# One shared bank for both softmax denominators, and two PSUM banks for the background work of attention

## What was changed

Head B's denominator is accumulated in row 65 of bank 4 by a matmul with 66 columns of weights (65 zeros, then a one), so that one reciprocal over two partitions gives both inverses, and two selecting weight matrices broadcast them. Bank 6 comes free: the plain projection writes bank 6 and the rotated one bank 7, the norms of Q and K and the V tiles use both banks, and the square for the norm is read from the finished Q or K in SBUF, no longer from the plain projection in PSUM.

```diff
+    selab = np.zeros((128, 256), BF)
+    selab[64, 0:128] = 1.0
+    selab[65, 128:256] = 1.0
+    d["selab"] = selab
...
-        dinv = ar_top("dinv", (65, 2 * QC), BF16)
+        dinv = ar_top("dinv", (66, QC), BF16)
...
-        zv_tok = vz4
+        vz5 = k.op("v", lambda e: e.memset(zv[:, 65:131], 0.0), inc="vec")
+        vz6 = k.op("v", lambda e: e.memset(zv[:, 131:132], 1.0), inc="vec")
+        zv_tok = vz6
...
                     wt0, sl0 = wtok[(mi0, c)]
-                    k.twait(k.takepr(7) + [wt0, last_xn, last_ln_act, old_tok])
+                    w = k.takepr(6) + [wt0, last_xn, last_ln_act, old_tok]
+                    if a:
+                        w += k.takepr(7) + [wtok[(mi0 + 1, c)][0]]
+                    k.twait(w)
                     wb0 = wsl[sl0]
                     for ccx in range(CC):
-                        tk = k.mmw(7, lambda e, ccx=ccx, q0=q0, wb0=wb0:
-                                   e.matmul(P[7][:], wb0[:, ccx * 128:ccx * 128 + 128],
+                        tk = k.mmw(6, lambda e, ccx=ccx, q0=q0, wb0=wb0:
+                                   e.matmul(P[6][:], wb0[:, ccx * 128:ccx * 128 + 128],
                                             sb["xn"][:, ccx * S + q0:ccx * S + q0 + QCA],
                                             start=(ccx == 0), stop=(ccx == CC - 1)),
                                    start=(ccx == 0), stop=(ccx == CC - 1), nowait=True)
                     wfree[sl0] = tk
-                    dst = (qsq_a if pair == 0 else ksq_a)[:, (qc % 2) * QCA:(qc % 2 + 1) * QCA]
-                    tsq = k.prd("s", 7, lambda e, dst=dst: e.square(dst, P[7][:]),
-                                waits=[prev_norm.get((pair, qc % 2))])
-                    prev_sq[(pair, qc % 2, c)] = tsq
                     dstQ = (QhF if pair == 0 else KhF)[:, (c % 2) * S:(c % 2) * S + S]
                     if a:
-                        t1 = k.prd("v", 7, lambda e, q0=q0: e.tensor_mul(
-                            rp1[:], P[7][:], csA[:, q0:q0 + QCA]),
-                            waits=[cst_tok, rope_prev[0], tsq])
                         wt1, sl1 = wtok[(mi0 + 1, c)]
-                        k.twait(k.takepr(7) + [wt1])
                         wb1 = wsl[sl1]
                         for ccx in range(CC):
                             tk = k.mmw(7, lambda e, ccx=ccx, q0=q0, wb1=wb1:
@@ -532,14 +538,22 @@
                                                 start=(ccx == 0), stop=(ccx == CC - 1)),
                                        start=(ccx == 0), stop=(ccx == CC - 1), nowait=True)
                         wfree[sl1] = tk
+                        t1 = k.prd("v", 6, lambda e, q0=q0: e.tensor_mul(
+                            rp1[:], P[6][:], csA[:, q0:q0 + QCA]),
+                            waits=[cst_tok, rope_prev[0]])
                         t2 = k.prd("v", 7, lambda e, q0=q0: e.tensor_mul(
                         tq = k.op("v", lambda e, q0=q0, dstQ=dstQ: e.tensor_add(
                             dstQ[:, q0:q0 + QCA], rp1[:], rp2[:]), waits=[t1, t2], inc="vec")
                         rope_prev[0] = tq
                     else:
-                        tq = k.prd("s", 7, lambda e, q0=q0, dstQ=dstQ: e.copy(
-                            dstQ[:, q0:q0 + QCA], P[7][:]), waits=[tsq])
+                        tq = k.prd("s", 6, lambda e, q0=q0, dstQ=dstQ: e.copy(
+                            dstQ[:, q0:q0 + QCA], P[6][:]))
+                    dst = (qsq_a if pair == 0 else ksq_a)[:, (qc % 2) * QCA:(qc % 2 + 1) * QCA]
+                    tsq = k.op("s", lambda e, dst=dst, dstQ=dstQ, q0=q0:
+                               e.square(dst, dstQ[:, q0:q0 + QCA]),
+                               waits=[tq, prev_norm.get((pair, qc % 2))], inc="act")
+                    prev_sq[(pair, qc % 2, c)] = tsq
                     info[("qk", qc, pair)] = tq
                 return f
...
-                        k.twait(k.takepr(7) + [prev_sq[(pair, qc % 2, c)]])
+                        bnk = 6 + pair
+                        k.twait(k.takepr(bnk) + [prev_sq[(pair, qc % 2, c)]])
...
-                            tn = k.mmw(7, lambda e, src_a=src_a, hh=hh:
-                                       e.matmul(P[7][32 * hh:32 * hh + 1, :],
+                            tn = k.mmw(bnk, lambda e, src_a=src_a, hh=hh, bnk=bnk:
+                                       e.matmul(P[bnk][32 * hh:32 * hh + 1, :],
...
-                        k.pw[7] = tn
+                        k.pw[bnk] = tn
...
-                            tr = k.prd("v", 7, lambda e, col=col, hh=hh:
+                            tr = k.prd("v", bnk, lambda e, col=col, hh=hh, bnk=bnk:
...
-                                                       P[7][32 * hh:32 * hh + 1, :],
+                                                       P[bnk][32 * hh:32 * hh + 1, :],
...
             def u_vt(tt):
                 def f():
                     wt_v, slot_v = wtok[(iv, c)]
-                    bnk = 7
+                    bnk = 6 + tt % 2
                     k.twait(k.takepr(bnk) + [wt_v, old_tok])
...
                     if first_d:
-                        w += k.takepr(4) + k.takepr(6) + [vt_done, zv_tok]
+                        w += k.takepr(4) + [vt_done, zv_tok]
...
-                    if (not a) or (pv_lo <= kt < pv_hi and pv_use is eb2):
-                        fa = k.mmw(4, lambda e, kt=kt, src=(pvA if not a else ebA),
-                                   st=first_d, sp=last_d:
+                    if not last_d:
+                        k.mmw(4, lambda e, dsrcB=dsrcB, st=first_d:
+                              e.matmul(P[4][0:66, 0:QC], zv[:, 66:132], dsrcB,
+                                       start=st, stop=False),
+                              start=first_d, stop=False, nowait=True, noinc=True)
+                    if (not a) or (in_pv and pv_use is eb2):
+                        fa = k.mmw(4, lambda e, kt=kt, src=(pvA if not a else ebA):
                                    e.matmul(P[4][0:65, 0:QC],
                                             VT[:, kt * 130:kt * 130 + 65],
-                                            src, start=st, stop=sp),
-                                   start=first_d, stop=last_d, nowait=True)
+                                            src, start=False, stop=False),
+                                   start=False, stop=False, nowait=True, noinc="force")
...
-                                       start=False, stop=False, nowait=True, noinc="force")
+                        k.mmw(4, lambda e, dsrcA=dsrcA:
+                              e.matmul(P[4][0:65, 0:QC], zv[:, 0:65], dsrcA,
+                                       start=False, stop=False),
+                              start=False, stop=False, nowait=True, noinc=True)
+                        fa = k.mmw(4, lambda e, kt=kt, pvA=pvA:
+                                   e.matmul(P[4][0:64, 0:QC],
+                                            VT[:, kt * 130:kt * 130 + 64],
+                                            pvA, start=False, stop=False),
+                                   start=False, stop=False, nowait=True, noinc="force")
                     else:
-                        fa = k.mmw(4, lambda e, dsrcA=dsrcA, st=first_d, sp=last_d:
+                        fa = k.mmw(4, lambda e, dsrcA=dsrcA:
                                    e.matmul(P[4][0:65, 0:QC], zv[:, 0:65], dsrcA,
-                                            start=st, stop=sp),
-                                   start=first_d, stop=last_d, nowait=True)
-                    fb = k.mmw(6, lambda e, dsrcB=dsrcB, st=first_d, sp=last_d:
-                               e.matmul(P[6][0:1, 0:QC], sb["ones_bf"][:, 0:1], dsrcB,
-                                        start=st, stop=sp),
-                               start=first_d, stop=last_d, nowait=True)
+                                            start=False, stop=False),
+                                   start=False, stop=False, nowait=True, noinc="force")
+                    if last_d:
+                        fa = k.mmw(4, lambda e, dsrcB=dsrcB:
+                                   e.matmul(P[4][0:66, 0:QC], zv[:, 66:132], dsrcB,
+                                            start=False, stop=True),
+                                   start=False, stop=True, nowait=True)
                     d_cnt[0] += 1
...
                     else:
-                        last_tok = fb
-                    if pv_use is eb2:
-                        econs[j % 2] = last_tok
-                    else:
-                        econs[j % 2] = last_tok
+                        last_tok = fa
+                    if last_d:
+                        k.pw[4] = last_tok
+                    econs[j % 2] = last_tok
+                    if pv_use is not eb2:
                         emcons[j % 2] = last_tok
                     del state[j]
...
-                    def _recipa(e, qc=qc, c=c):
+                    def _recipa(e):
```

(50 more changed lines are left out.)

## The computation

```python
# causal stage: the softmax runs over all keys, the mask is applied behind it
scores = einsum('bqhd,bkhd->bhqk', rope(q), rope(k)) / sqrt(d)
coefs = softmax(scores)
coefs = where(causal, coefs, 0.0)
out = einsum('bhqk,bkhd->bqhd', coefs, v).reshape(B, S, H) @ w_o.T
...
# windowed stage: j <= i and j >= i - 256
weights = softmax(Q @ K.T * scale + mask)
out = (weights @ V).reshape(B, T, D_MODEL) @ Wo.T
...
x = x + attn_a(layernorm(x)); x = x + ffn(layernorm(x))
x = x + attn_b(layernorm(x)); x = x + ffn(layernorm(x))
```

## Where the time went without the edit

| | us |
|---|---|
| time, median of 3 runs | 6533.0 |
| range of the runs | 6527.89 to 6702.48 |
| time of the profiled execution | 6527.89 |
| its span, core 6 | 6526.3 |
| TensorE busy in it | 4256.5 |
| VectorE busy in it | 2043.9 |
| ScalarE busy in it | 1200.0 |

### One profiled run, no edit

How to read it: one execution, slowest core, us unless ns; L and a number is a source line. 1 busy time by engine, 2 the same in 40 slices (tenths; PEclk the granted TensorE clock), 3 DMA queues, 4 the chain that set the end, 5 groups by cost and what they waited for, 6 DMA issues and landing times.

```text
span 6526.3 us, 50966 instructions; the slowest of 8 cores (6503.9 to 6526.3 us)
## 1 busy us (share of the span) xinstructions
PE 4256.5 (65%) x17749; PEld 1678.6 (26%) x18000; DVE 2043.9 (31%) x3179; ACT 1200.0 (18%) x1558; POOL 10.0 (0%) x23
## 2 busy tenths in 40 slices
PE   0001566666666673898989855656665568988988
PEld 0000222222222221343434322222222123333333
DVE  0003333433343335212121243554445522112121
ACT  0001043333333421101010111222222110101010
POOL 0000000000000000000000000000000000000000
PEclk9998788888888886999989876655555789999999
DMA  9995000000000000333433310000000023333334
GB/s 134 120 111 71 8 9 9 1 9 9 9 2 0 1 21 10 120 132 113 143 116 131 111 58 5 5 10 5 5 2 0 21 78 120 126 126 122 126 122 156
DMA packets 72788, 404.12 MB, mean 62 GB/s; under 512 B 8384, under 2 KB 8768, under 8 KB 44128
## 3 DMA queue, kind: packets, MB, share of 16 engines
q1 hardware_dynamic: 70192, 342.06, 14.9%
q0 software_dynamic: 2352, 58.79, 8.0%
HBM read 451.22 MB, written 67.11 MB: 79 GB/s over the span
## 4 chain that ended last, share of the span: by engine, by line
PE 58%; DVE 19%; another core or an unknown queue 8%; issue 6%; ACT 5%; DMA 2%; DVEq 0%; POOL 0%; ACTq 0%; SPq 0%; POOLq 0%
PE PPa L1094 8%; PE PPb L1101 7%; PE P L1142 7%; PE P L511 5%; PE P L1131 3%; PE P L615 3%; PE PPa L1058 3%; PE P L797 3%; ACT ebuf L715 3%; PE PPb L1065 3%; PE P L803 2%; DVE nacc L566 2%; PE P L530 2%; PE P L766 2%
## 5 line engine op out<-in xcount | busy, mean ns | idle before, releaser
L1094 PE MATMUL PPa<-xn,eg 128*128 128x512 bf16 x2040 | 578.1, 435 | 0.3 <-issue 0.2
L715 ACT ACTIVATE ebuf<-PPa,bias_sb 128x1024 bf16<-128x1024 f32 (+1 forms) x376 | 367.5, 977 | 915.9 <-PE PPa L700 913.1
L1101 PE MATMUL PPb<-xn,eg 128*128 128x512 bf16 x1972 | 515.0, 401 | 5.5 <-issue 1.5
L362 PE MATMUL PPa<-lnbf,ones_bf 128*128 128x512 bf16 x125 | 64.6, 517 | 637.9 <-ACT lnbf L352 622.5
L1108 DVE TENSOR_TENSOR t2b<-silu_t,PPb 128x512 bf16<-128x512 bf16 x256 | 175.8, 687 | 910.8 <-PE PPb L1101 906.8
L1142 PE MATMUL P<-hh,dw 128*128 128x512 bf16 x2004 | 449.5, 379 | 2.3
L715 ACT ACTIVATE ebuf<-PPb,bias_sb 128x1024 bf16<-128x1024 f32 (+1 forms) x376 | 367.0, 976 | 428.0 <-PE PPb L700 427.9
L511 PE MATMUL P<-xn,w 128*128 128x512 bf16 x979 | 333.5, 498 | 121.5 <-ACT Qh L541 37.7
L1106 ACT ACTIVATE silu_t<-PPa 128x512 bf16<-128x512 f32 x256 | 152.8, 597 | 1130.5 <-PE PPa L1094 1105.8
L615 PE MATMUL P<-w,xn 128*128 128x128 bf16 x2048 | 223.3, 276 | 131.8 <-DVE VT L623 130.7
L1101 PEld LDWEIGHTS PPb<-xn,eg 128*128 128x128 bf16 x2048 | 215.6, 105 | 292.8 <-issue 90.8
(11 more groups left out here) (151 smaller groups left out, 4300.9 us busy)
## 6 DMA issues: line engine op xcount, KB each, us to landing
eg<-expgu_bf SPq DMA_DIRECT2D x128, 1024.0 KB, 4.8
sgsu<-sgsu_bf SPq DMA_DIRECT2D x128, 512.0 KB, 3.5
dw<-dwcc_bf SPq DMA_DIRECT2D x64, 1024.0 KB, 5.8
sd<-sd_bf SPq DMA_DIRECT2D x64, 512.0 KB, 3.5
expgu_bf<-expgu POOLq DMA_DIRECT2D x4, 4096.0 KB, 420.4
x<-xin SPq DMA_DIRECT2D x8, 1024.0 KB, 130.1
sgsu_bf<-sgsu POOLq DMA_DIRECT2D x1, 8192.0 KB, 288.9
dwcc_bf<-dwcc POOLq DMA_DIRECT2D x1, 8192.0 KB, 552.3
```

The costliest lines, as they stand in the source:

```text
L715: e.activation(dst, src, AF.Exp, bias=bias_ap[:, 0:1], scale=0.125),
L1094: e.matmul(P[pp][:], eg_sl[sl][:, (h2 * 8 + ccx) * 128:(h2 * 8 + ccx) * 128 + 128], sb["xn"][:, ccx * S + q0:ccx * S + q0 + QCA], start=(c ...
L1101: e.matmul(P[2 + pp][:], eg_sl[sl][:, 2048 + (h2 * 8 + ccx) * 128:2048 + (h2 * 8 + ccx) * 128 + 128], sb["xn"][:, ccx * S + q0:ccx * S + q ...
```

## A guess before measuring

TensorE was taken to set the pace in both attention stages, often waiting for VectorE or ScalarE to empty a PSUM bank. Removed waits 493 us, less 40, plus 45 for clock: net about 498 us, so 6035 us, between 5900 and 6190.

## Timing with the edit

The kernel now needs 8.3% less time.

The kernel after takes 5983.96 us (median of 11 runs, lowest 5979.11) where the kernel before takes 6533.0. The ratio of the undisturbed runs is 0.9166, 95% interval 0.915 to 0.9183: 8.3% faster, some 549 us. In some executions of either kernel the cores of one die run at a lower clock and take longer; all times and ratios from here on are of executions, or of cores, without that, but for the timeline lines of the kernel with wide weights, which are taken where the granted clock is 1.00 as in the lines they stand beside.

What follows compares the result with a forecast made beforehand.

Steps and rivals of the forecast that it cites:

- strongest way to no gain: Attention stages: removed waits return at the next step, only the reciprocals' 30 us or so survive, 6500 us; within 2%: 0.03.
- The second projection's wait: Rotated projection no longer waits for the square and the first rope product: 138.5 us, all of it on the path.
- the late square: The square waits for the finished rope and stands on ScalarE ahead of the exponentials: estimated 40 us back.
- The K norm: K norm no longer waits for the Q norm's reductions: 90 of 118.3 us counted, since the next unit meets part.
- The V tiles: V tiles alternate between two banks: 95 of 130.7 us counted, since VectorE's in-order queue still delays some copies.
- One reciprocal for two: One reciprocal over two partitions, inside the broadcast matmul's waits: 100 us counted in the causal stage, 70 in the windowed.
- TensorE's instructions stay as many as they were: Whole change: TensorE's instruction count stays unchanged; no gain or cost was attached to it.
- A higher clock: Windowed stage: with fewer gaps TensorE gets a higher granted clock than 0.61, estimated at 45 us.

## Review

### Why the prediction was nearly right, and where its terms were not

The forecast was 6035 us, between 5900 and 6190; the kernel takes 5984, 549 us less than before. The main cause of the gain is that TensorE stands less often behind VectorE and ScalarE in the attention stages. Two changes do that, and each was measured by itself. Moving the background work from one PSUM bank to two gave 309 us (6293 us with all of it put back on one bank, 5984 without). Inverting both denominators in one reciprocal gave 190 us on top of wide weights (6483 to 6293 us), and a second reciprocal put into the final kernel cost 177. Widening one matmul's weights gave the last 50. The forecast's strongest way to no gain, that the waits return at the next step, happened in small part only: the wait for the normalised outputs, right behind the matmul that broadcasts the inverses, grew from 169.8 to 184.5 us.

- **The second projection's wait, 138.5 us, and the late square, 40 us back.** The rotated projection was to stop waiting for the bank that the plain one had filled. Undersized: with the projections alone put back on one bank the kernel took 6168 us, 184 more, where these two terms give 98. The step that missed is the wait taken from one line. On the one bank the next projection also stood behind the K norm's reductions on VectorE (81.5 us against 29.0) and behind ScalarE's copies (41.7 against 19.8).
- **The square behind the rope costs 40 us.** The square, now taken from the finished Q or K, was to hold up the exponentials on ScalarE. No such cost was found. With the square read early again in the causal stage the kernel took 5990 us, no less than 5984. The K norm's wait fell from 44.2 to 13.0 us, and the waits for the reductions and for the bias rose by 30 and 14; TensorE's wait for the exponentials fell by 6.5 us only (39.3 to 32.8). In that kernel the first rope product waits for the square, as it did before, so this shows that the early square gains nothing, and not that the late one is free.
- **The K norm, 90 us.** It was to stop waiting for the Q norm's reductions. Its bank was not put back by itself; of the 309 us for the banks, 309 - 184 - 95 = 30 remain for it. But the wait for the reductions is one wait that shows at two lines: it stood at the K norm in the kernel before (118.3 us), and at the next projection where the projections alone share a bank. So the 184 us hold part of this term, and only the two together can be judged: 309 - 95 = 214 us measured, where 138.5 - 40 + 90 = 188.5 were counted.
- **The V tiles, 95 us.** Right in size (6079 us with them put back), but not as it was argued. The copies' waits did return, 89 us of them, but 56 us went at the matmul that broadcasts the inverses, which comes later and finds VectorE done. Idle time accounts for 32 us; 66 us are TensorE's busy time, 34 of them in the windowed loop, with the granted clock there at 0.64 in place of 0.69.
- **One reciprocal for two, 170 us.** Right: 177 to 190. A reader of the two profiles alone would say 31 us, since the wait behind the reciprocal fell only from 240.7 to 209.7 us. Two things stand behind that difference: with the background work as before the same wait is 153.7 us, 87.0 less, and giving the V tiles two banks adds 56 us to it again (it is 153.5 us with the V tiles alone put back on one), since TensorE then comes to it earlier.
- **"TensorE's instructions stay as many as they were".** True, and it hid a term. Head B's denominator used one column of weights between matmuls of 64 to 128 columns. In its trace this load begins 0.34 us after the load ahead of it, and the matmuls start 0.34 and 0.31 us apart; with 66 columns they start 0.24 and 0.22 us apart, at a granted clock of 1.00 in both. The kernel before with only these weights widened to 128 columns took 6483 us: 50 us of 549. The Trainium skill, page "TensorEngine Tiling (Array Packing)", section "Key Properties", says that changing the tiling mode, and not just the tile, drains the TensorE. If one column counts as another mode than 65 to 128 columns do, the rows agree, with about 0.1 us at each such change. No run here tells a drain from a load that is merely held back.
- **A higher clock, 45 us.** Undersized. It was counted for the windowed stage; in that stage's loop TensorE's busy time fell from 634.7 to 546.9 us, by 88, as the granted clock rose from 0.59 to 0.69. Between the kernel with one bank and the final one, TensorE's busy time for the same 18000 matmuls fell from 4169.3 to 4064.4 us, by 105 us, while the waits went; the windowed loop's granted clock rose from 0.62 to 0.69. Part of the waits' price was paid in slow matmuls. That does not hold for every wait: the second reciprocal, put back, added 163 us of idle time and only 8 of busy time. What sets the difference stays open.

So the total came out 51 us too high by errors of both signs, and in part it came that close by luck. The waits were to give 453 us, and TensorE's idle time fell by 354 us, or by 294 if the matmuls that the trace of before lacks are counted as busy. Busy time was to give 45 us, and it fell by 192 to 252. That the waits would go was right; how much of their price lies in busy time, and the width of the weights, were not foreseen.

### What to carry to other kernels

Waits listed by line are not a sum: with an engine that works in order behind them, taking one away lengthens another, and the price of each is had by putting one part back (the reciprocal's wait fell by 31 us and was worth 177). A wait that TensorE no longer has can also be repaid in clock, so that its price exceeds the idle time that goes (here 95 us for 32 at the V tiles; not so at the reciprocal). Look at the starts of neighbouring matmuls too: a matmul with one column of weights between wide ones cost TensorE more time here than a wide one in its place (0.65 us from the start ahead of it to the start behind it, against 0.46).

### What the runs showed of the hardware

- A 1-column weight load between 65- and 128-column matmuls did not overlap the matmul ahead of it, and a 128-column load in its place did: starts 0.34 and 0.31 us apart became 0.24 and 0.22 us, at matmuls of 0.38 us and a granted clock of 1.00. In the trace of the kernel before, 64 columns behind 65 make the long step too (starts at 1516.69 and 1517.00 us).
- A reciprocal's time did not depend on one or two partitions: 3355 ns for 512 columns and 1755 ns for 256, for the first reciprocal of a block in the kernel before (one partition) and for the only one in the kernel after (two).
- In the windowed loop TensorE's busy time went with the granted clock: 602.7 us at 0.62, 581.1 at 0.64 and 546.9 at 0.69, which come to 374, 372 and 377 us when multiplied.
